# Scores of both units of a row tile in one block: four row tiles of 32 rows in place of two of 64, every second slot, in a two layer cross attention kernel

## The chip, the cores and the metric

The kernel runs on one core of one Trainium2 chip. The metric is the device time of one execution in microseconds (us). TensorE does the matmuls and writes PSUM, VectorE and ScalarE read PSUM, GpSimd and SyncE serve the rest, and DMA queues move data.

## The reference, cut to what matters

Two cross attention layers follow each other on `x` (4 batches of 2048 rows of 512) against one context (4 batches of 77 rows of 512). Each layer has 16 heads of 32.

```python
# layer 0
xn = layernorm(x, gamma_x, beta_x);  fn = layernorm(ctx, gamma_f, beta_f)
q, k, v = xn @ Wq, fn @ Wk, fn @ Wv              # 16 heads of 32
w = softmax(q k^T / sqrt(32))                    # 77 keys
x = x + w v
# layer 1
Q, K, V = x @ Wq.T + bq, ctx @ Wk.T + bk, ctx @ Wv.T + bv
context = softmax(Q K^T / sqrt(32)) V
y = context @ W_o.T + b_o + x
out = (y - mean(y)) / sqrt(var(y) + eps) * ln_gamma + ln_beta
```

## The kernel before, in words

**Tiles.** Rows go in 16 blocks of 512, four row tiles of 128 each. A row tile has two units per layer: unit u is tile `u // 2`, heads 0 to 7 or 8 to 15 (`u % 2`, the half). So a layer of a block has 8 units, and the kernel has 256.

**Rounds and slots.** A software pipeline runs in rounds `m` from -1 to 17. A round has 16 slots, written (layer, u): (0, 0) to (0, 7) for layer 0 of block m, (1, 0) to (1, 7) for layer 1 of block m - 1. Every engine has its own list of the same slots, in program order, and semaphores tie them. In slot u:

- TensorE makes the scores of unit u + 2 (`make_scores`), then the slot's misc work (`do_misc`), then weighs the values of unit u - 1 into the single bank `heads_out` (`weigh_values`).
- VectorE finds the top of each head of unit u + 1 (`find_top`), takes the low part of the misc item of place 0 of the slot before, subtracts the top into `prob` (`subtract_top`), inverts the denominators of unit u - 2 (`invert`), takes the misc item of place 1 of the slot before, and writes unit u - 2 divided (`norm_heads`). In half of the slots LayerNorm statistics follow.
- ScalarE takes the high part of misc items and makes two exponents of unit u + 1, one rounded to f16 (`parts[HI]`), one in f32 in place. GpSimd makes their difference (`low_part`, `parts[LO]`) and other elementwise work.
- SyncE issues two transposing DMAs per unit (`probT <- part`), and loads, copies and stores of rows. Each fourth block the keys and values of the next batch are loaded into `k_now` and `v_now`.

**Precision.** Each matmul of the reference is three, high by high, high by low, low by high: f16 pairs for scores and values, fp32r pairs for projections.

**Misc work.** `plan` puts it into the slots: qa0 to qa3 are layer 0's query projections of a later block, qb0 to qb3 layer 1's, wo0 to wo3 the output projection (12 matmuls of 512 columns each), zT, xT and cT are transposes of a row tile (4 matmuls each). Two names in a slot are interleaved, the transposes in the middle of the projection. The steady plan:

```python
plan = {(0, 0): ("cT2", "qb2"), (0, 1): (None, "qb3"), (0, 2): ("zT0", "wo1"), (0, 3): ("zT1", "cT3"),
        (0, 4): ("zT2", "wo2"), (0, 5): ("zT3", "wo3"), (0, 6): (None, "qa0"), (0, 7): (None, "qa1"),
        (1, 0): (None, "qa2"), (1, 1): (None, "qa3"), (1, 2): ("xT0", "xT1"), (1, 3): (None, "xT2"),
        (1, 4): ("cT0", "xT3"), (1, 5): (None, "wo0"), (1, 6): ("cT1", "qb0"), (1, 7): (None, "qb1")}
```

Misc items take three PSUM banks in turn, in the order place 0, place 1 of each slot, so an item waits until VectorE has taken the one three before it. `wo` waits for its `cT`, and the first `qa` and `qb` for the fourth `zT` and `xT`.

**Scores.** `k_now` holds, for each 128 rows of the key dimension (four heads), a block diagonal: head r of the four on rows 32 r to 32 r + 31 and columns 77 r to 77 r + 76, zeros elsewhere. A unit has two such groups (`g`). Each is multiplied in two row tiles of 64 rows (two heads, 154 columns), each row tile writing a PSUM bank of its own; a unit has 12 matmuls. `scores` is four banks, two for each half, so that the two units of a tile alternate. A unit's scores wait for `s_sub` at n - 2, the subtraction of the unit two before.

**Semaphores that the change touches:** `s_scores` (units whose scores are made), `s_sub` (units subtracted), `s_low` (misc items taken). `by_rows` and `by_heads` are the access patterns with which ScalarE and GpSimd put the order of `prob` into the order of `parts`.

Of the kernel before, what the change touches and what calls it, by code (L numbers as in the profile page):

```python
# [13 lines left out]
P = 128  # L14
HI, LO = 0, 1
# [26 lines left out]
def build(nc, x, ctx_in, ctxT_in, wq0, wk0, wv0, gx, bx, gf, bf, w1T, bq1, bk1, bv1, woT, bo, lng, lnb, out):  # L42
    B, T, D = x.shape
    C = ctx_in.shape[1]
    H = 16
    HD = D // H
# [4 lines left out]
    PER_BATCH = T // ROWS  # L51
    UNITS = 2 * TILES
    GH = P // HD
    GK = GH * C
# [11 lines left out]
    for j in range(CH):  # L66
        a, b = P * j // C, min(-(-min(P * (j + 1), UK) // C), UK // C)
# [6 lines left out]
    def is_int(n, top):  # L74

        return isinstance(n, int) and n <= top
# [46 lines left out]
    MISC = Order(items_of_round, where, FIRST)  # L123
# [21 lines left out]
    def unit(layer, b, u):  # L145

        if layer == 0:
            return u + 1 if isinstance(b, int) and b == 0 else b * (2 * UNITS) + (u + 1 - UNITS)
        return b * (2 * UNITS) + (u + 1 + (UNITS if isinstance(b, int) and b == BLOCKS - 1 else 2 * UNITS))
# [9 lines left out]
    def unit_at(m, layer, u):  # L159

        if u < 0:
            at = (1, m - 2, u + UNITS) if layer == 0 else (0, m, u + UNITS)
        elif u < UNITS:
            at = (layer, m - layer, u)
        else:
            at = (1, m - 1, u - UNITS) if layer == 0 else (0, m + 1, u - UNITS)
        return at if exists(at[1]) else None

    ctx = ExitStack()
    with ctx:  # L170
        def sb(name, shape, dt=F32):
            return ctx.enter_context(nc.sbuf_tensor(name, shape, dt))

        def sem(name):
            return ctx.enter_context(nc.semaphore(name))
# [3 lines left out]
        scores = ctx.enter_context(nc.psum_tensor("scores", [P, 2, 2, 512], F32))  # L179
# [11 lines left out]
        k_now = [sb(f"k_now{l}", [P, 2, H // GH, GK], F16) for l in range(2)]  # L191
# [16 lines left out]
        prob = [prob_all[:, i * UK:(i + 1) * UK] for i in range(2)]  # L208
        parts = [[sb(f"part{i}{s}", [P, UP], F16) for s in range(2)] for i in range(2)]
        probT = [[sb(f"probT{i}{s}", [P, CH, P], F16) for s in range(TURNS)] for i in range(2)]  # L210
        top = sb("top", [P, 2, 8])
# [21 lines left out]
        s_low = sem("low_taken")  # L233
        s_scores = sem("scores_made")
        s_top = sem("top_found")
        s_sub = sem("top_subtracted")
# [17 lines left out]
        s_k = [sem(f"keys_ready{l}") for l in range(2)]  # L254
# [61 lines left out]
        def key_bank(g):  # L316
            return scores[:, g // 2, g % 2, :]

        def value_bank(b):
            return (misc[:, 0, :], misc[:, 1, :], misc[:, 2, :], heads_out[:])[b]  # L320
# [3 lines left out]

        def by_rows(a):

            return a.rearrange("p (r g c) -> p r g c", r=2, g=2)

        def by_heads(a):

            return a.rearrange("p (g r c) -> p r g c", r=2, g=2)

        block = ctx.enter_context(nc.Block())

# [182 lines left out]
        def _(pool):  # L517
# [71 lines left out]
            def low_part(layer, b, u):  # L589

                n = unit(layer, b, u)
                pool.wait_ge(s_exp, n)
                before = turns(layer, b, u - 2)
                if not is_int(before, 0):
                    pool.wait_ge(s_turned[LO][(u - 2) % TURNS], before * 16)
                pool.tensor_tensor(by_heads(parts[LO][u % 2][:, 0:UK]), by_rows(prob[u % 2]),  # L596
                                   by_heads(parts[HI][u % 2][:, 0:UK]), ALU.subtract).then_inc(s_plow, 1)
# [81 lines left out]
        def _(pe):  # L679
            pe.wait_ge(s_id, 2)  # L680
            for q, l in enumerate(LAYERS):
# [7 lines left out]
                if q == 0:  # L689

                    pe.wait_ge(s_cz, B)
                    for k in range(KC):
                        for b in range(B):
                            mm = pe.transpose(value_bank(k)[:, b * C:(b + 1) * C], zc[0:C, b, k * P:(k + 1) * P],
                                              ident[0:C, 0:C])
# [3 lines left out]
                for b in range(B):  # L699
# [4 lines left out]
                    n = 0  # L704
                    for k in range(KC):
                        for i, j in ((HI, HI), (HI, LO), (LO, HI)):
                            mm = pe.matmul(value_bank(b)[0:C, :], fT[l][i][:, k, b * C:(b + 1) * C], wv[j][:, k, :],
                                           start=(n == 0), stop=(n == 3 * KC - 1))
# [17 lines left out]
            def second_query_bias():  # L726

                pe.wait_ge(s_bo, 16)
                pe.wait_ge(s_wraw[1], 16 * 3)
                for g in range(KC):  # L730
                    for k in range(KC):
                        mm = pe.matmul(key_bank(3)[:, g:g + 1], w_raw[1][:, k, g * P:(g + 1) * P],
                                       cols[:, BO, k:k + 1], start=(k == 0), stop=(k == KC - 1))
                    mm.then_inc(s_bias1, 1)
# [53 lines left out]

            def make_scores(layer, b, u):

                t, half = u // 2, u % 2
                n = unit(layer, b, u)
                if u < 2:
                    pe.wait_ge(s_low, MISC.done("qb" if layer else "qa", 2 * u + 1, b))
                    if u == 0:
                        pe.wait_ge(s_k[layer], (b // PER_BATCH) * (16 * GH) + 16 * GH)
                if not is_int(n, 2):
                    pe.wait_ge(s_sub, n - 2)
                elif u == 1:
                    pe.wait_ge(s_bq1, 1)  # L800
                q = qT[layer]
                for g in range(2):
                    for n, (i, j) in enumerate(((HI, HI), (HI, LO), (LO, HI))):
                        for r in range(2):
                            rows, cs = slice(r * 64, (r + 1) * 64), slice(r * 2 * C, (r + 1) * 2 * C)
                            mm = pe.matmul(scores[:, half, r, g * 2 * C:(g + 1) * 2 * C],  # L806
                                           q[i][rows, 2 * half + g, t * P:(t + 1) * P],
                                           k_now[layer][rows, j, 2 * half + g, cs], start=(n == 0), stop=(n == 2),
                                           skip_group_check=True)
                mm.then_inc(s_scores, 1)  # L810

            def weigh_values(layer, b, u):
                n = unit(layer, b, u)
                if not is_int(n, 1):
                    pe.wait_ge(s_norm, n - 1)
                if u == 0:
                    pe.wait_ge(s_v[layer], (b // PER_BATCH) * 16 + 16)
                half, y = u % 2, heads_out

                for i in (HI, LO):  # L820
                    pe.wait_ge(s_turned[i][u % TURNS], turns(layer, b, u) * 16)
                for c, (h0, h1, s) in enumerate(spans):
                    for i, j in ((HI, HI), (HI, LO), (LO, HI)):
                        mm = pe.matmul(y[:, h0 * VW:h1 * VW], probT[i][u % TURNS][:, c, :],  # L824
                                       vnow(layer, j, half, s, h1 - h0),
                                       start=(c == 0 and i == HI and j == HI),
                                       stop=(c == CH - 1 and i == LO), skip_group_check=True)
                mm.then_inc(s_pv, 1)

            def round_(m, odd):  # L830
                for layer in range(2):
                    for u in range(UNITS):
                        last, after_next = (unit_at(m, layer, u + i) for i in (-1, 2))
                        if after_next:
                            make_scores(*after_next)
                        do_misc(m, odd, layer, u, 1, midway=lambda: do_misc(m, odd, layer, u, 0))
                        if is_int(m, -1) and (layer, u) == (1, 3):
                            second_query_bias()
                        if last:
                            weigh_values(*last)  # L840

            for m in range(FIRST, BLOCKS + 2):
                round_(m, m % 2)
# [146 lines left out]
        def _(dve):  # L990
# [136 lines left out]
                dve.bn_aggr(mv2[:, t, :], stat2[:, t, :]).then_inc(s_stat2, 1)  # L1127

            def seen_scores(u):
                return scores[:, u % 2, :, 0:GK].rearrange("p g (h c) -> p g h c", c=C), \  # L1130
                    top[:, u % 2, :].rearrange("p (g h) -> p g h", g=2)

            def find_top(layer, b, u):

                s, mx = seen_scores(u)
                dve.wait_ge(s_scores, unit(layer, b, u))
                dve.tensor_reduce(mx, s, AX.X, ALU.max).then_inc(s_top, 1)  # L1137

            def subtract_top(layer, b, u):
                n = unit(layer, b, u)  # L1140
                s, mx = seen_scores(u)
                dve.wait_ge(s_top, n)
                if not is_int(n, 2):
                    dve.wait_ge(s_plow, n - 2)
                dve.tensor_tensor(prob[u % 2].rearrange("p (g h c) -> p g h c", g=2, c=C), s,  # L1145
                                  mx.unsqueeze(3).to_broadcast([P, 2, GH, C]),
                                  ALU.subtract).then_inc(s_sub, 1)

            y = heads_out[:, 0:8 * VW].rearrange("p (h v) -> p h v", v=VW)
# [76 lines left out]
            for t in range(1, TILES):  # L1226
                n = 2 * TILES * (BLOCKS - 1) + 2 * t
                r = zc[:, t, :]
# [41 lines left out]
```

## Time and profile before

| | |
|---|---|
| median of 3 runs | 1133.63 us (1130.73 to 1137.61) |
| the profiled execution | 1132.53 us, span 1130.8 us |
| mean granted TensorE clock | 0.966 of 2.4 GHz |
| busy: TensorE, its weight loads | 90%, 71% |
| busy: VectorE, GpSimd, ScalarE | 79%, 64%, 56% |
| DMA | 154.75 MB, mean 137 GB/s |

The span runs from the first to the last instruction of the profiled execution. In the rows PE is TensorE, PEld its weight loads, DVE VectorE, ACT ScalarE, POOL GpSimd, SPq SyncE's queue. "<-" in brackets names what ended an idle time. L12 is line 12 of the kernel before. A matmul's recorded duration includes its way through the array, so that durations of neighbours overlap; its pace is read from starts, or from the chain's pieces.

### The profile page before, as it was taken

Reading aid. Unit: us, or ns where it says so; the run is one execution under the profiler, and the core shown is the slowest. Engines: PE = TensorE matmul, PEld = TensorE weight load, DVE = VectorE, ACT = ScalarE, POOL = GpSimd, SP = SyncE. Lnnn points to the kernel's source line nnn. Section 1 sums busy time; section 2 is a strip of 40 time slices with the busy share of each in tenths; the row PEclk is TensorE's granted clock in tenths of the full one; section 3 lists DMA queues with packets and bytes.
Section 4 is the critical chain, followed back from the end, with each engine's and each line's share of the span. In section 5 each row is a group of like instructions: output and inputs, shape, how many; then the busy total and the mean of one; then the engine's idle time right before and its main releaser. Section 6 shows DMA issues by size and latency. Waiting matters only on the chain.

```text
span 1130.8 us, 27304 instructions
## 1 busy us (share of the span) xinstructions
PE 1018.9 (90%) x10256; PEld 808.1 (71%) x10256; DVE 893.6 (79%) x1860; ACT 632.5 (56%) x991; POOL 722.8 (64%) x977
## 2 busy tenths in 40 slices
PE   5983989999899999999899999999999999998975
PEld 4772767777677777777777777777777777776764
DVE  5855578888878888888888888888888888888675
ACT  3534355656555655656565656566566656565442
POOL 4205355686758577685768586776767685867664
PEclk9976899999989999999999999999999999999888
DMA  7637367575756778585766677584757587565533
GB/s 258 205 91 158 102 135 145 101 172 102 160 122 144 139 139 168 107 167 99 165 127 160 123 158 147 117 163 108 176 110 164 112 170 136 120 127 99 112 81 85
DMA packets 394403, 154.75 MB, mean 137 GB/s; under 512 B 362733, under 2 KB 363245, under 8 KB 394273
## 3 DMA queue, kind: packets, MB, share of 16 engines
q1 hardware_dynamic: 394273, 153.02, 64.0%
q8 instruction: 82, 1.34, 0.5%
q14 instruction: 48, 0.39, 0.1%
HBM read 29.69 MB, written 21.32 MB: 45 GB/s over the span
## 4 chain that ended last, share of the span: by engine, by line
PE 67%; DVE 10%; DMA 7%; ACT 5%; issue 4%; POOL 3%; SPq 2%; POOLq 0%; DVEq 0%; ACTq 0%
PE misc L673 33%; PE misc L784 14%; PE heads_out L824 9%; PE scores L806 7%; DMA probT<-part 5%; PE misc L770 4%; DVE prob L1145 2%; ACT part L942 1%; DVE top L1137 1%; DVE xT L1117 1%; DMA xin<-xnew 1%; DVE zc L1107 1%; DVE stat L1122 1%; ACT xT L925 1%; ACT prob L943 1%
## 5 line engine op out<-in xcount | busy, mean ns | idle before, releaser
L596 POOL TENSOR_TENSOR part<-prob,part 128x616 f16<-128x616 f32 x256 | 337.4, 1318 | 299.6 <-ACT prob L943 286.0
L673 PE MATMUL misc<-xT,w_q 128*128 128x512 f32 x1536 | 402.1, 408 | 4.0 <-DVE xT L1117 3.9
L673 PEld LDWEIGHTS misc<-xT,w_q 128*128 128x128 f32 x1536 | 280.6, 191 | 74.2 <-DVE xT L1117 4.9
L942 ACT ACTIVATE part<-prob 128x616 f16<-128x616 f32 x256 | 182.7, 714 | 194.8 <-DVE prob L1145 142.2
L824 PEld LDWEIGHTS heads_out<-v_now,probT 128*128 128x128 f16 x3840 | 161.9, 99 | 118.3 <-issue 75.6
L824 PE MATMUL heads_out<-v_now,probT 128*128 128x66 f16 (+1 forms) x3840 | 190.5, 203 | 57.9 <-DMA probT<-part 28.8
L784 PE MATMUL misc<-w_o,cT 128*128 128x512 f32 x768 | 208.8, 412 | 16.8 <-DVE xT L1117 9.2
L1145 DVE TENSOR_TENSOR prob<-scores,top 128x616 f32<-128x616 f32 x256 | 203.4, 795 | 8.3 <-POOL part L596 3.7
L923 ACT ACTIVATE q_all<-misc,cols 128x512 f16<-128x512 f32 x128 | 88.1, 688 | 209.2 <-PE misc L673 209.2
L1137 DVE TENSOR_REDUCE top<-scores 128x8 f32<-128x616 f32 x256 | 199.3, 779 | 0.9 <-PE scores L806 0.9
L943 ACT ACTIVATE prob<-prob 128x616 f32<-128x616 f32 x256 | 180.1, 703 | 0.0
L784 PEld LDWEIGHTS misc<-w_o,cT 128*128 128x128 f32 x768 | 138.9, 192 | 51.6 <-DVE xT L1117 11.7
L806 PE MATMUL scores<-k_now,q_all 64*128 64x154 f16 x3072 | 150.8, 232 | 4.0 <-DVE prob L1145 4.0
L1154 DVE RECIPROCAL rden<-heads_out 128x8 f32<-128x8 f32 x256 | 52.0, 203 | 118.0 <-PE heads_out L824 117.9
L806 PEld LDWEIGHTS scores<-k_now,q_all 64*128 64x128 f16 x3072 | 100.7, 95 | 20.3 <-DVE prob L1145 5.1
L1114 DVE SCALAR_TENSOR_TENSOR q_all<-misc,cols,q_all 128x512 f16<-128x512 f32 x128 | 95.6, 747 | 16.5 <-ACT q_all L923 16.5
L1117 DVE TENSOR_TENSOR xT<-misc,xT 128x512 fp32r<-128x512 f32 x128 | 85.7, 671 | 26.5 <-ACT xT L925 24.7
L574 POOL TENSOR_TENSOR x<-x,xin 128x512 f32<-128x512 f32 x64 | 82.1, 1282 | 10.6 <-DVE x L1163 10.6
L585 POOL TENSOR_TENSOR zc<-zc,rows_bc 128x512 f32<-128x512 f32 x61 | 78.3, 1284 | 5.5 <-ACT zc L932 5.5
L587 POOL TENSOR_TENSOR zc<-zc,rows_bc 128x512 f32<-128x512 f32 x61 | 78.3, 1284 | 4.8
L532 POOL TENSOR_TENSOR rstd<-rstd,minus_half 128x1 f32<-128x1 f32 (+1 forms) x129 | 74.5, 577 | 10.1
L925 ACT ACTIVATE xT<-misc 128x512 fp32r<-128x512 f32 x128 | 74.5, 584 | 9.1 <-PE misc L770 9.1
(89 smaller groups left out, 911.3 us busy)
## 6 DMA issues: line engine op xcount, KB each, us to landing
xnew<-x SPq DMA_DIRECT2D x64, 256.0 KB, 3.0
xin<-xnew SPq DMA_DIRECT2D x64, 256.0 KB, 2.6
result<-zc SPq DMA_DIRECT2D x64, 256.0 KB, 3.3
probT<-part SPq DMA_TRANSPOSE x512, 2.7
value_images<-v_now SPq DMA_DIRECT2D x2, 1584.0 KB, 7.9
v_now<-value_images SPq DMA_DIRECT2D x8, 396.0 KB, 3.6
x<-w_turned SPq DMA_DIRECT2D x3, 1024.0 KB, 6.7
k_now<-k_all SPq DMA_DIRECT2D x32, 38.5 KB, 2.2
```

The lines of the kernel that those rows point to most:

```text
L596: pool.tensor_tensor(by_heads(parts[LO][u % 2][:, 0:UK]), by_rows(prob[u % 2]), by_heads(parts[HI][u % 2][:, 0:UK]), ALU.subtract).then_in ...
L673: mm = pe.matmul(dst, w[a][:, k, g * P:(g + 1) * P], act[b][:, k, :], start=(n == 0), stop=(n == 3 * KC - 1))
L784: mm = pe.matmul(bank, cT[i][:, k, t * P:(t + 1) * P], w_o[j][:, k, :], start=(n == 0), stop=(n == 3 * KC - 1))
L806: mm = pe.matmul(scores[:, half, r, g * 2 * C:(g + 1) * 2 * C], q[i][rows, 2 * half + g, t * P:(t + 1) * P], k_now[layer][rows, j, 2 * hal ...
L824: mm = pe.matmul(y[:, h0 * VW:h1 * VW], probT[i][u % TURNS][:, c, :], vnow(layer, j, half, s, h1 - h0), start=(c == 0 and i == HI and j == ...
L923: act.activation(dst, src, ACT.Identity, bias=cols[:, bias_col[kind], t:t + 1]).then_inc(s_high, 1)
L942: act.activation(by_heads(parts[HI][u % 2][:, 0:UK]), by_rows(p), ACT.Exp).then_inc(s_phigh, 1)
L943: act.activation(p, p, ACT.Exp).then_inc(s_exp, 1)
L1114: dve.scalar_tensor_tensor(dst, src, cols[:, bias_col[kind], t:t + 1], high, ALU.add, ALU.subtract).then_inc(s_low, 1)
L1117: dve.tensor_tensor(dst, src, high.bitcast(F32), ALU.subtract).then_inc(s_low, 1)
L1137: dve.tensor_reduce(mx, s, AX.X, ALU.max).then_inc(s_top, 1)
L1145: dve.tensor_tensor(prob[u % 2].rearrange("p (g h c) -> p g h c", g=2, c=C), s, mx.unsqueeze(3).to_broadcast([P, 2, GH, C]), ALU.subtract) ...
```

## The change

A tile's scores are made at once, in every second slot. `make_scores` is called for even u alone and makes units u and u + 1, with `s_scores` raised by two. Each head is a matmul of its own: 32 rows, 77 columns, in four row tiles, row tile r writing bank r. That is 48 matmuls for a tile. Bank r now holds head r of each group of four, for both units, so `find_top` and `subtract_top` read all four banks (two heads in each), `prob` has the order (head in the group, group), and `by_rows` and `by_heads` run over four and two. The block waits for `s_sub` at n - 1, the unit just before, and for all four tiles' queries at u = 0. In the slot it now stands behind the misc work, ahead of the value weighting.

```diff
-            return a.rearrange("p (r g c) -> p r g c", r=2, g=2)      # by_rows; by_heads likewise
+            return a.rearrange("p (r g c) -> p r g c", r=GH, g=2)
...
             def make_scores(layer, b, u):
-                t, half = u // 2, u % 2
+                t = u // 2
                 n = unit(layer, b, u)
-                if u < 2:
-                    pe.wait_ge(s_low, MISC.done("qb" if layer else "qa", 2 * u + 1, b))
-                    if u == 0:
-                        pe.wait_ge(s_k[layer], (b // PER_BATCH) * (16 * GH) + 16 * GH)
-                if not is_int(n, 2):
-                    pe.wait_ge(s_sub, n - 2)
-                elif u == 1:
+                if u == 0:
+                    pe.wait_ge(s_low, MISC.done("qb" if layer else "qa", 3, b))
+                    pe.wait_ge(s_k[layer], (b // PER_BATCH) * (16 * GH) + 16 * GH)
+                if is_int(n, 1):
                     pe.wait_ge(s_bq1, 1)
+                else:
+                    pe.wait_ge(s_sub, n - 1)
                 q = qT[layer]
-                for g in range(2):
-                    for n, (i, j) in enumerate(((HI, HI), (HI, LO), (LO, HI))):
-                        for r in range(2):
-                            rows, cs = slice(r * 64, (r + 1) * 64), slice(r * 2 * C, (r + 1) * 2 * C)
-                            mm = pe.matmul(scores[:, half, r, g * 2 * C:(g + 1) * 2 * C],
-                                           q[i][rows, 2 * half + g, t * P:(t + 1) * P],
-                                           k_now[layer][rows, j, 2 * half + g, cs], start=(n == 0), stop=(n == 2),
-                                           skip_group_check=True)
-                mm.then_inc(s_scores, 1)
+                for half in range(2):
+                    for g in range(2):
+                        f = 2 * half + g
+                        for n, (i, j) in enumerate(((HI, HI), (HI, LO), (LO, HI))):
+                            for r in range(GH):
+                                rows = slice(r * HD, (r + 1) * HD)
+                                mm = pe.matmul(key_bank(r)[:, f * C:(f + 1) * C], q[i][rows, f, t * P:(t + 1) * P],
+                                               k_now[layer][rows, j, f, r * C:(r + 1) * C], start=(n == 0),
+                                               stop=(n == 2), skip_group_check=True)
+                mm.then_inc(s_scores, 2)
...
                         last, after_next = (unit_at(m, layer, u + i) for i in (-1, 2))
-                        if after_next:
-                            make_scores(*after_next)
                         do_misc(m, odd, layer, u, 1, midway=lambda: do_misc(m, odd, layer, u, 0))
                         if is_int(m, -1) and (layer, u) == (1, 3):
                             second_query_bias()
+                        if after_next and u % 2 == 0:
+                            make_scores(*after_next)
                         if last:
                             weigh_values(*last)
...
             def seen_scores(u):
-                return scores[:, u % 2, :, 0:GK].rearrange("p g (h c) -> p g h c", c=C), \
-                    top[:, u % 2, :].rearrange("p (g h) -> p g h", g=2)
+                half = u % 2
+                banks = scores[:].rearrange("p a b c -> p (a b) c")[:, :, half * 2 * C:(half + 1) * 2 * C]
+                return banks.rearrange("p r (g c) -> p r g c", c=C), \
+                    top[:, half, :].rearrange("p (r g) -> p r g", g=2)
...
-                dve.tensor_tensor(prob[u % 2].rearrange("p (g h c) -> p g h c", g=2, c=C), s,
-                                  mx.unsqueeze(3).to_broadcast([P, 2, GH, C]),
+                dve.tensor_tensor(prob[u % 2].rearrange("p (r g c) -> p r g c", g=2, c=C), s,
+                                  mx.unsqueeze(3).to_broadcast([P, GH, 2, C]),
                                   ALU.subtract).then_inc(s_sub, 1)
```

## Rows read from the trace of the kernel before

**Rows 1.** The page, busy us, share of the span, instructions:

```profile
PE 1018.9 (90%) x10256; PEld 808.1 (71%) x10256; DVE 893.6 (79%) x1860; ACT 632.5 (56%) x991; POOL 722.8 (64%) x977
```

**Rows 2.** The page, the chain that ended last, shares by engine:

```profile
PE 67%; DVE 10%; DMA 7%; ACT 5%; issue 4%; POOL 3%; SPq 2%; POOLq 0%; DVEq 0%; ACTq 0%
```

**Rows 3.** The chain piece by piece: start us, length us, what:

```profile
480.15 0.57 PE heads_out L824 x15
480.72 0.51 PE scores L806 x12
481.23 2.97 PE misc L673 x12
```

**Rows 4.** Timeline of TensorE, slots (0, 2) to (0, 6): start us, length us:

```profile
586.12 0.57 PE L806 MATMUL scores<-k_now,q_all 64*128 64x154 f16 x12
...
590.62 0.57 PE L806 MATMUL scores<-k_now,q_all 64*128 64x154 f16 x12
...
593.98 1.67 PE L784 MATMUL misc<-w_o,cT 128*128 128x512 f32 x6 [0.70 <-DVE xT L1117]
...
597.98 0.57 PE L806 MATMUL scores<-k_now,q_all 64*128 64x154 f16 x12
```

**Rows 5.** Timeline of VectorE, slots (0, 3) and (0, 4):

```profile
589.38 0.69 DVE L1117 TENSOR_TENSOR xT<-misc,xT 128x512 fp32r<-128x512 f32 x1 [0.42 <-ACT xT L925]
589.99 0.79 DVE L1145 TENSOR_TENSOR prob<-scores,top 128x616 f32<-128x616 f32 x1
...
590.85 0.65 DVE L1107 TENSOR_TENSOR zc<-misc,x 128x512 f32<-128x512 f32 x1
591.41 0.41 DVE L1163 TENSOR_TENSOR x<-heads_out,rden 128x256 f32<-128x256 f32 x1
591.74 0.68 DVE L1122 BATCH_NORM_STATS2 stat<-zc 128x6 f32<-128x512 f32 x1
...
592.56 0.77 DVE L1137 TENSOR_REDUCE top<-scores 128x8 f32<-128x616 f32 x1
593.24 0.68 DVE L1117 TENSOR_TENSOR xT<-misc,xT 128x512 fp32r<-128x512 f32 x1
```

**Rows 6.** Timeline of TensorE, the eight transposes of slot (1, 2), round by round:

```profile
240.28 1.09 PE L770 MATMUL misc<-ident,x 128*128 128x128 f32 x8
302.17 1.09 PE L770 MATMUL misc<-ident,x 128*128 128x128 f32 x8
368.69 1.09 PE L770 MATMUL misc<-ident,x 128*128 128x128 f32 x8
...
993.37 1.09 PE L770 MATMUL misc<-ident,x 128*128 128x128 f32 x8
```

**Rows 7.** Line 806 from 500.80 to 500.910 and to 501.255: counts, ns min/median/max:

```profile
L806 PE MATMUL scores<-k_now,q_all x2: 238/238/238, 500.9 to 500.9; 64*128 64x154 f16 x2
...
L806 PE MATMUL scores<-k_now,q_all x12: 224/227/238, 500.9 to 501.3; 64*128 64x154 f16 x12
```

**Rows 8.** Line 824 from 500.20 to 500.260 and to 500.320:

```profile
L824 PE MATMUL heads_out<-v_now,probT x1: 192/192/192, 500.3 to 500.3; 128*128 128x66 f16 x1
...
L824 PE MATMUL heads_out<-v_now,probT x3: 192/193/194, 500.3 to 500.3; 128*128 128x66 f16 x3
```

**Rows 9.** TensorE in slots (1, 4), (1, 5): timeline, then busy us, granted clock, DMA:

```profile
311.00 1.16 PE L824 MATMUL heads_out<-v_now,probT 128*128 128x66 f16 x15 [2.67 <-DMA probT<-part]
...
313.07 4.89 PE L784 MATMUL misc<-w_o,cT 128*128 128x512 f32 x12
...
311.00:312.00 1.00, 1.00 (x15) 0.50 0.90 195
```

**Rows 10.** Groups by line and shape: count, busy us, mean ns, idle before:

```profile
L1137 DVE TENSOR_REDUCE top<-scores 128x8 f32<-128x616 f32 x256 | 199.3, 779 | 0.9 <-PE scores L806 0.9
...
L942 ACT ACTIVATE part<-prob 128x616 f16<-128x616 f32 x256 | 182.7, 714 | 194.8 <-DVE prob L1145 142.2 <-DMA probT<-part 50.7
L943 ACT ACTIVATE prob<-prob 128x616 f32<-128x616 f32 x256 | 180.1, 703 | 0.0
```

More of the change, by code:

```diff
@@ L325, in by_rows @@
         def by_rows(a):
-            return a.rearrange("p (r g c) -> p r g c", r=2, g=2)
+            return a.rearrange("p (r g c) -> p r g c", r=GH, g=2)
         def by_heads(a):
-            return a.rearrange("p (g r c) -> p r g c", r=2, g=2)
+            return a.rearrange("p (g r c) -> p r g c", r=GH, g=2)
         block = ctx.enter_context(nc.Block())
```

## The prediction

> **What bounds the kernel now.** I read the page first. TensorE is busy for 90% of the span and VectorE for 79% [rows 1], and the chain that ended last runs through TensorE for 67% of the span [rows 2]. So TensorE sets most of the time, but a busy share doesn't say where. I then read the chain piece by piece over one round (16 slots; a slot serves one unit) [rows 3]. Where TensorE binds, a slot is three pieces end to end: value weighting 0.57 us (0.65 to 0.66 from its start to the next start), scores 0.51 us, and one projection 2.97 us, together 4.05 us. The scores are an eighth of the slot, and all of it lies on the chain there.
>
> It isn't so in every slot. The stretch from (0, 2) to (0, 4) shows it [rows 4]: in slot (0, 3) TensorE has only two transposes, and in (0, 4) it idles 0.70 us until VectorE has copied `xT`, which frees the bank it wants. VectorE works there without a gap that matters [rows 5]. A second such stretch is (1, 2) to (1, 5), where TensorE has eight transposes and then four. The x8 transposes mark the rounds: one without a wait takes 61.89 us (240.28 to 302.17), and the twelve from 240.28 to 993.37 take 753.09, a mean of 62.76 [rows 6]. My two readings of the slots: ten of sixteen are bound by TensorE, six by VectorE and what follows it. The change must be costed in each kind.
>
> **The arithmetic of the new scores.** Before, a tile's two units take 24 matmuls of 64 rows and 154 columns, in two row tiles, and half of each key block is zeros. Now it is 48 of 32 rows and 77 columns, in four row tiles. What sets their pace? Of a block, 2 matmuls had started by 500.910 and all 12 by 501.255 [rows 7]: five steps of two in 0.345 us, 69 ns a pair, and 154 columns at the granted 2.4 GHz are 64 ns. So the row tiles run side by side and the columns set the pace. Lower bound for the new form: 12 groups of four, 77 columns or 32 ns each and 4 ns between, 0.43 us, plus the 0.10 us by which a block now exceeds its pairs (0.51 less 6 x 0.069): 0.53 us. Upper bound: weight loads or starts that can't go side by side across four row tiles. The nearest rows are of the value weighting, one load and one matmul of all 128 rows at a time: 15 in 0.57 us of chain, and 30 ns apart (1 started by 500.260, 3 by 500.320) for 66 columns [rows 3, 8]. 48 at 30 ns, and the 0.10, would be 1.54 us. I take 0.53, since two tiles already show no such price. Against 2 x 0.51 us before, a tile saves 0.49 us of TensorE; with eight tiles in a round that is 3.9 us, with 128 tiles 63 us, if nothing else changed.
>
> The Trainium skill (TensorE: Matmul & The Clock Gate, LDWEIGHTS) speaks against the change: it says a load's time goes by its columns, so a load of 32 rows costs as much as one of 128, and it gives columns over 1.2 GHz, for 128 columns an estimate of 107 ns. This trace disagrees with the figure for f16, 30 ns apart [rows 8]; taken singly, 48 loads of it would be 5.1 us a tile. That the count of loads doubles while their work halves is the part of the rule that stays a threat.
>
> **What the move does.** This is the term I expect to decide. All four banks now hold a pair of units, so scores aren't double buffered any more: one wait for `s_sub` at n - 1 where there was n - 2, and the block stands behind the slot's misc work instead of at its start. For odd units that is early. For even units it is late: before, VectorE found them made about 2 us and more ahead (the block of slot (0, 3) started at 590.62, and its `find_top` at 592.56) [rows 4, 5]. Now VectorE can begin `find_top` only at slot start + 2.89 + 0.53 + 0.09 us = 3.5 us (3.96 us with four transposes in the slot, 3.34 for 2.89). Queued behind it, in order, are the copies of the slot before, `subtract_top`, `invert` and `norm_heads`; and TensorE's next weighting waits for `norm_heads`, its next misc for the copies.
>
> I walked a round with start to start distances on VectorE [rows 5]: `find_top` 0.81 (its 779 ns and a gap [rows 10]; 0.69 before a copy), transposed copy 0.61, `subtract_top` and `invert` 0.84 together (0.86 here), second copy 0.56 (0.67 for a query), `norm_heads` 0.33 (ready after 0.41), statistics 0.82. TensorE, start to start too: projection 2.89, four transposes 0.45 to 0.49, weighting 0.65 (the chain's 2.97 and 0.57 are the same 3.54), scores 0.53; 0.06 to 0.09 for a wakeup.
>
> In a TensorE-bound pair of slots nothing waits: (1, 0) and (1, 1), 8.10 us, become 7.61. `norm_heads` ends at 6.3 us, wanted at 7.0. Four such pairs save 2.0 us a round.
>
> From (0, 2) to (0, 5), counting from the start of (0, 2): `find_top` starts at 3.34 + 0.53 + 0.09 = 3.96 and `norm_heads` ends at 3.96 + 0.69 + 0.61 + 0.84 + 0.56 + 0.41 = 7.07. TensorE had finished (0, 3)'s transposes by 4.52 + 0.93 = 5.45, so the weighting waits to 7.15 and the slot ends at 7.80. VectorE, after its statistics, starts the next `find_top` at 7.07 - 0.08 + 0.82 = 7.81, copies `zT1` from 8.50 to 9.18, and wo2, which wants that bank, starts at 9.24: its 3.34, then 0.53 and 0.65, end (0, 4) at 13.76. The next `find_top` is again held to 9.24 + 3.96 = 13.20, the copy of `zT2` ends at 14.57, wo3 waits for it, and (0, 5) ends at 18.62. Before, the four slots took 4.50 us, then 7.36 for two, then about 4.51 again, 16.37 in all [rows 4]. Loss 2.25 us.
>
> From (1, 2) to (1, 5), from the start of (1, 2): its transposes end at 0.93, the new scores wait for `subtract_top` to 1.07, and the weighting waits for `norm_heads` to 2.24: slot end 2.89. The next `find_top` starts at 2.08, `norm_heads` ends at 5.31, slot end 6.04; then at 7.85, slot end 8.58. The copy of `cT0` ends at 9.41 and wo0 starts at 9.54: slot end 13.08. Before, a round without DMA waits leaves 12.15 us for these four slots (61.89 less 16.37, less two pairs of 8.10 and two of 8.58, which have one or two blocks of transposes beside the projections). Loss 0.9 us.
>
> Sum of a round: -2.0 + 2.25 + 0.95 = +1.2 us. About 15 rounds of the span have this shape: +18 us. In the first and the last round TensorE waits for VectorE and for turned probabilities either way; I put them at nothing, within 3 us.
>
> **Clock and DMA.** Longer idling of TensorE has a second price. In the round that began at 302.17, after 2.67 us of waiting for turned probabilities, the granted clock fell from 1.00 to 0.50, and wo0 (2.97 us elsewhere) took 4.89 [rows 9]; that round lasted 66.52 [rows 6]. My walk puts 2.0 us of idling before one weighting of that same stretch, in every round, and the deadline of two units' turning comes 0.4 to 1.0 us sooner after their `subtract_top`. I add 0.4 us a round, 6 us: half the 0.9 us by which the mean round exceeds the clean one [rows 6].
>
> **What costs nothing.** `find_top` and `subtract_top` read the same 616 values over four banks, not two; its 779 ns stay [rows 10]. On ScalarE the rearranged exponent costs 714 ns against 703 in order [rows 10], so twice as many runs cost some 11 ns more, under 44% idle; GpSimd's low part, rearranged the same way, is on an engine 36% idle [rows 1]. Key reloads on SyncE's queue wait for a count that comes a slot earlier, so nothing behind them is late by it. The wait for all four query tiles is met slots ahead: qa3 stands in (1, 1), its scores in (1, 6).
>
> **The forecast.** +24 us on the profiled execution's own 1132.5 gives 1156.5; the median of the runs is 1.1 higher: 1157 us. A measurement of this kernel tells about 0.5%, 5.7 us, from no change.
>
> **Rivals.** (A) The forecast: the late hand-over costs more than the columns save. 1135 to 1185 us; chance 0.52. (B) Four row tiles don't load or start side by side. Every 0.1 us on a block costs 128 x 0.1 = 13 us, since the block is now ahead of `find_top` as well. At 17 ns a matmul (0.92 us a block) it is 1207 us, at the 30 of rows 8 (1.54 us) 1286. For it: no row has four tiles. Against: rows 7. Chance 0.19. The Trainium skill (same page, Wait — 56ns, not 53.3ns?) has a floor of about 25 ns between any two matmul starts; by it a block would be 1.3 us, an estimate of 1256 us, and the two starts within one step of rows 7 speak against it across row tiles. (C) The clock falls in every round in (1, 3) to (1, 5): 15 x 1.9 us in place of the 6, 1180 us; chance 0.10. (D) The other side: VectorE catches up. The place is its wait in `find_top` at odd slots; if the two bound stretches lose less than the 2.0 us that the four free pairs save, the kernel is faster. It would need the later `find_top` to be paid out of idling that VectorE already has, as it is elsewhere; with both stretches at no loss, 1133.6 - 15 x 2.0 = 1104 us. Some idling is there: 0.42 us before a copy in that very stretch [rows 5]. Chance 0.14. (E) The terms cancel, 1128 to 1139: 0.05.
>
> Chances, with A's lower edge: faster 0.14, the same 0.12, slower 0.74. The range reaches down into E and up into B: 1130 to 1212 us. A's own is 1137 to 1180.
>
> **What would show it.** Right: a score block of about 0.53 us on the chain, pairs of TensorE-bound slots near 7.6 us, VectorE waiting for `scores` in odd slots where it never did (now 0.9 us in all [rows 10]), and the weighting in (0, 3) waiting for `norm_heads` by 1.7 us. The steady round is near 64 us. Wrong in the first term if a score block is over 0.65 us; wrong in the second if rounds are under 62 us with blocks of 0.53.

## The result: 4.8% slower, and the profile after

The changed kernel takes 1189.46 us (median of 4 runs, 1185.8 to 1191.66) against 1134.38 us, a ratio of 1.048 with a 95% interval of 1.0445 to 1.0512. It is slower, as forecast, but by 55 us where 24 were forecast. The profiled execution has a span of 1187.0 us and a mean granted clock of 0.923, where it was 1130.8 us and 0.966.

The page and the groups by line and shape (count, busy us, mean ns, idle before it and what ended it) of the changed kernel, to be read against [rows 1, 2, 10]:

```profile
PE 993.2 (84%) x13328; PEld 787.9 (66%) x13328; DVE 884.0 (74%) x1860; ACT 640.1 (54%) x991; POOL 721.2 (61%) x977
...
PE 55%; DVE 11%; POOL 10%; ACT 8%; DMA 7%; issue 6%; SPq 4%; POOLq 0%; ACTq 0%; DVEq 0%
...
L784 PE MATMUL misc<-w_o,cT 128*128 128x512 f32 x768 | 230.9, 446 | 45.2 <-DVE xT L1117 29.7 <-DVE cT L1117 15.3
L1139 DVE TENSOR_REDUCE top<-scores 128x8 f32<-128x616 f32 x256 | 201.6, 788 | 180.5 <-PE scores L807 180.5
L807 PE MATMUL scores<-k_now,q_all 32*128 32x77 f16 x6144 | 83.7, 203 | 11.0 <-DVE prob L1147 9.0 <-DVE cols L1218 0.3
```

TensorE has less to do, but only by 26 us (993 against 1019), where 128 blocks shorter by 0.49 us are 63; and it is on less of the chain (55% against 67%). VectorE's `find_top` (788 ns each, 779 before) now waits for scores for 180.5 us in all, where it had waited 0.9. And the output projection, which the change doesn't touch, has a mean matmul of 446 ns where the page before had 412. That last row is the one to stop at: matmuls that nothing in the code changed have become slower.

The rounds, by the same transposes as [rows 6]:

```profile
178.76 1.07 PE L770 MATMUL misc<-ident,x 128*128 128x128 f32 x8
242.48 1.07 PE L770 MATMUL misc<-ident,x 128*128 128x128 f32 x8
...
1047.22 1.07 PE L770 MATMUL misc<-ident,x 128*128 128x128 f32 x8
```

Thirteen rounds take 868.46 us, 66.80 each. Before, from 178.40, thirteen took 814.97, 62.69 each. The difference, 53.5 us, is all but the whole of the result; the first and the last rounds add 3 us or less.

The stretch from (0, 3) to (0, 6) in a round, TensorE's timeline, against [rows 4]:

```profile
211.79 0.61 PE L807 MATMUL scores<-k_now,q_all 32*128 32x77 f16 x48
212.33 0.73 PE L824 MATMUL heads_out<-v_now,probT 128*128 128x66 f16 x15
...
214.02 0.66 PE L770 MATMUL misc<-ident,zc 128*128 128x128 f32 x4 [0.49 <-DVE xT L1117]
215.73 0.72 PE L824 MATMUL heads_out<-v_now,probT 128*128 128x66 f16 x15 [1.05 <-DVE x L1165]
217.82 1.66 PE L784 MATMUL misc<-w_o,cT 128*128 128x512 f32 x6 [1.37 <-DVE xT L1117]
...
221.25 0.60 PE L807 MATMUL scores<-k_now,q_all 32*128 32x77 f16 x48
221.79 0.73 PE L824 MATMUL heads_out<-v_now,probT 128*128 128x66 f16 x15
223.36 1.66 PE L784 MATMUL misc<-w_o,cT 128*128 128x512 f32 x6 [0.84 <-DVE xT L1117]
...
226.70 0.73 PE L824 MATMUL heads_out<-v_now,probT 128*128 128x66 f16 x15
```

A block of 48 starts at 211.79 and the weighting behind it at 212.33: 0.54 us. Then four waits on VectorE in three slots (0.49, 1.05, 1.37, 0.84 us). The last three stand where the walk had put them; the first, ahead of the second transposes of (0, 3), it didn't have. The same place some five rounds later, timeline, then windows of 1 us (busy us, granted clock):

```profile
548.70 0.72 PE L824 MATMUL heads_out<-v_now,probT 128*128 128x66 f16 x15 [1.05 <-DVE x L1165]
550.79 2.93 PE L784 MATMUL misc<-w_o,cT 128*128 128x512 f32 x6 [1.37 <-DVE xT L1117]
...
551.00:552.00 1.00, 1.00 (x3) 0.50 0.31 65
552.00:553.00 1.00, 1.00 (x4) 0.50 1.25 186
```

These two waits are the same to a hundredth, but now the granted clock has fallen to 0.50 (1.2 GHz) and the first six matmuls of wo2 take 2.93 us in place of 1.66.

### The profile page after: what moved, and what is told of

Same layout as the page of the kernel before. It is cut to its first block, busy times and chain, and to the rows that moved or that the text cites. A ratio compares the mean times of both kernels' runs of the same rounds, so it can differ in the third digit from the quotient of the medians.

```text
span 1187.0 us, 33416 instructions
## 1 busy us (share of the span) xinstructions
PE 993.2 (84%) x13328; PEld 787.9 (66%) x13328; DVE 884.0 (74%) x1860; ACT 640.1 (54%) x991; POOL 721.2 (61%) x977
## 4 chain that ended last, share of the span: by engine, by line
PE 55%; DVE 11%; POOL 10%; ACT 8%; DMA 7%; issue 6%; SPq 4%; POOLq 0%; ACTq 0%; DVEq 0%
PE misc L673 23%; PE misc L784 17%; PE heads_out L824 6%; DMA probT<-part 5%; PE scores L807 4%; POOL part L596 4%; PE misc L770 4%; DVE prob L1147 3%; ACT part L942 3%; DVE xT L1117 2%; ACT prob L943 2%; DVE top L1139 2%; POOL x L574 1%; DMA xin<-xnew 1%; POOL zc L585 1%
## 5 line engine op out<-in xcount | busy, mean ns | idle before, releaser
L596 POOL TENSOR_TENSOR part<-prob,part 128x616 f16<-128x616 f32 x256 | 338.0, 1321 | 358.7 <-ACT prob L943 351.4
L942 ACT ACTIVATE part<-prob 128x616 f16<-128x616 f32 x256 | 186.5, 729 | 384.6 <-DVE prob L1147 306.5
L1139 DVE TENSOR_REDUCE top<-scores 128x8 f32<-128x616 f32 x256 | 201.6, 788 | 180.5 <-PE scores L807 180.5
L824 PE MATMUL heads_out<-v_now,probT 128*128 128x66 f16 (+1 forms) x3840 | 195.3, 206 | 96.9 <-DMA probT<-part 46.2
L784 PE MATMUL misc<-w_o,cT 128*128 128x512 f32 x768 | 230.9, 446 | 45.2 <-DVE xT L1117 29.7
L784 PEld LDWEIGHTS misc<-w_o,cT 128*128 128x128 f32 x768 | 154.1, 212 | 80.2 <-DVE xT L1117 32.9
L807 PEld LDWEIGHTS scores<-k_now,q_all 32*128 32x128 f16 x6144 | 66.3, 99 | 53.1 <-issue 37.9
L1114 DVE SCALAR_TENSOR_TENSOR q_all<-misc,cols,q_all 128x512 f16<-128x512 f32 x128 | 90.8, 710 | 12.0 <-ACT q_all L923 11.7
L807 PE MATMUL scores<-k_now,q_all 32*128 32x77 f16 x6144 | 83.7, 203 | 11.0 <-DVE prob L1147 9.0
```

What stands on the lines that cost most here:

```text
L784: mm = pe.matmul(bank, cT[i][:, k, t * P:(t + 1) * P], w_o[j][:, k, :], start=(n == 0), stop=(n == 3 * KC - 1))
L807: mm = pe.matmul(key_bank(r)[:, f * C:(f + 1) * C], q[i][rows, f, t * P:(t + 1) * P], k_now[layer][rows, j, f, r * C:(r + 1) * C], start=( ...
L942: act.activation(by_heads(parts[HI][u % 2][:, 0:UK]), by_rows(p), ACT.Exp).then_inc(s_phigh, 1)
L1114: dve.scalar_tensor_tensor(dst, src, cols[:, bias_col[kind], t:t + 1], high, ALU.add, ALU.subtract).then_inc(s_low, 1)
```

## The experiments

In the tables, half clock time is the length of the stretches in which the granted clock was 0.5, summed over the thirteen rounds (for each window of a fortieth of a round: its length, times one less its mean clock, times two). For the kernel before it is 10.2 us, for the changed one 92.2 us, of which TensorE was busy 84.1.

### Where the block stands: pair_early

```diff
+                        if after_next and u % 2 == 0:
+                            make_scores(*after_next)
                         do_misc(m, odd, layer, u, 1, midway=lambda: do_misc(m, odd, layer, u, 0))
-                        if after_next and u % 2 == 0:
-                            make_scores(*after_next)
```

> The changed kernel with one edit: the block of both units stands at the start of the even slots, ahead of the misc work. Theory 1 (the late hand-over is what costs): VectorE's wait for scores, 180 us in the changed kernel, falls under 40 us; in its place TensorE waits for the subtraction at the start of (0, 4) and (0, 6), some 2 us each a round; 1105 to 1140 us. Theory 2 (the price is the single buffering, the wait for the unit just before): that wait now stands three microseconds earlier in the slot, so 1189 us or more.

Measured: 1153.3 us, ratio to the kernel before 1.0132 (1.0099 to 1.0165). The wait of VectorE is gone, and a smaller one of TensorE stands in its place:

```profile
L1139 DVE TENSOR_REDUCE top<-scores 128x8 f32<-128x616 f32 x256 | 199.4, 779 | 5.5 <-PE scores L807 4.8
L807 PE MATMUL scores<-k_now,q_all 32*128 32x77 f16 x6144 | 84.4, 204 | 66.3 <-DVE prob L1147 66.0 <-DVE cols L1218 0.3
```

In slot (0, 4), by TensorE's timeline, it is 2 us, as the expectation said:

```profile
662.65 0.60 PE L807 MATMUL scores<-k_now,q_all 32*128 32x77 f16 x48 [2.08 <-DVE prob L1147]
```

So some 36 of the 55 us come from the block's place (39 by the ratios). In thirteen rounds it is 40 us, of which TensorE waits 25 less, and 15 are its own work, which takes less time since the clock falls less. The time missed the stated window by 13 us: the clock still fell (half clock time 68.4 us), which I had once more not priced. Single buffering does cost something, 66 us of waiting, but less than the late hand-over.

### The place alone, with two buffers: unit_late

```diff
-                        if after_next:
-                            make_scores(*after_next)
                         do_misc(m, odd, layer, u, 1, midway=lambda: do_misc(m, odd, layer, u, 0))
...
+                        if after_next:
+                            make_scores(*after_next)
```

> The kernel before with one edit: each unit's scores stand behind the slot's misc work. Row tiles of 64 rows, a block for each unit and two buffers are kept. Theory 1 (late hand-over): the two stretches lose as much as in the changed kernel or more and no columns are saved, 1220 to 1265 us, with VectorE waiting for scores by over 150 us. Theory 2 (single buffering): 1134 us within 1%.

Measured: 1222.43 us, ratio 1.0746 (1.071 to 1.0782). VectorE's `find_top` waits 232 us for scores, with both buffers in place:

```profile
L1137 DVE TENSOR_REDUCE top<-scores 128x8 f32<-128x616 f32 x256 | 203.5, 795 | 232.3 <-PE scores L806 232.2
```

Lateness alone makes the kernel 85 us slower than the 1137.46 us of the runs beside it. In thirteen rounds it is 83 us, of which TensorE waits 71 more and is busy 12 more. So the loss is mainly waiting, and the clock has a small part in it (half clock time is 27.2 us). Theory 2 falls: the wait on the unit just before isn't needed for the loss.

### The row tiles, in both places: pair_64rows and early_64rows

Both units in one block, with the changed kernel's waits, in the old form:

```diff
-                            for r in range(GH):
-                                rows = slice(r * HD, (r + 1) * HD)
-                                mm = pe.matmul(key_bank(r)[:, f * C:(f + 1) * C], ...)
+                            for r in range(2):
+                                rows, cs = slice(r * 64, (r + 1) * 64), slice(r * 2 * C, (r + 1) * 2 * C)
+                                mm = pe.matmul(scores[:, half, r, g * 2 * C:(g + 1) * 2 * C], ...)
```

> Both units at once at the changed kernel's place, with its waits, but in the old form: 24 matmuls of 64 rows and 154 columns. If the columns saved are worth what was said (0.49 us a tile, all of it on the path), it is 1189 + 63 = 1252 us, 1235 to 1265, with a block near 0.93 to 1.0 us. If the block's length is hidden behind other waits, under 1210.

> Both units at once at the start of the even slots, in the old form of 64 rows and 154 columns. Behind the misc work the old form cost 26 us more than the new one, for a block of 0.91 against 0.53 us (128 x 0.38 = 49 us). If the columns are worth more where VectorE doesn't wait for the block: 1153 + 35 to 50 = 1188 to 1203 us. If no more than there: 1170 to 1185.

Measured: 1215.73 us (ratio 1.0722, 1.0638 to 1.0805) behind the misc work, and 1194.15 us (1.052, 1.0481 to 1.056) at the start of the slot. The block in the first, TensorE's timeline:

```profile
583.85 0.97 PE L806 MATMUL scores<-k_now,q_all 64*128 64x154 f16 x24
584.76 0.73 PE L824 MATMUL heads_out<-v_now,probT 128*128 128x66 f16 x15
```

It is 0.91 us from start to start, less than the 2 x 0.51 of [rows 3]: putting two units together already saves some 0.1 us. I put that down to the change from one form of matmul to the next, which no run varies by itself. The row tiles themselves save 0.91 - 0.54 = 0.37 us a tile, 47 us in all if every block lay on the path. They are worth 26 us where VectorE waits for the block (against 1189.46) and 41 us where it doesn't (against 1153.3). I had expected 63 us in the first place, and the window was missed by 19 us; in the second the time fell into its window. The four row tiles are a gain by themselves. Starts within a block of the changed kernel confirm the pace, line 807 from 565.00 to 565.200, to 565.300, to 565.028 and to 565.430:

```profile
L807 PE MATMUL scores<-k_now,q_all x20: 191/196/205, 565.0 to 565.2; 32*128 32x77 f16 x20
...
L807 PE MATMUL scores<-k_now,q_all x32: 191/195/205, 565.0 to 565.3; 32*128 32x77 f16 x32
...
L807 PE MATMUL scores<-k_now,q_all x4: 203/204/205, 565.0 to 565.0; 32*128 32x77 f16 x4
...
L807 PE MATMUL scores<-k_now,q_all x48: 191/194/205, 565.0 to 565.4; 32*128 32x77 f16 x48
```

Twelve in 0.1 us are 33 ns for four. The last two lines are the counts by 565.028 and by 565.430: eleven steps of four in 0.402 us are 36.5 ns each, where 77 columns at 2.4 GHz are 32 and the prediction had 36.

### The clock by itself: pair_fill, fill_03, fill_13, fill_bound

These leave every block, hand-over and semaphore where it is and give TensorE something to do while it idles: matmuls of constants, into the bank that the slot's last transposes then overwrite.

```diff
+            def fill(m, layer, u):
+                return {(0, 3): 6, (1, 3): 8}.get((layer, u), 0) if 1 <= m < BLOCKS else 0
...
+                    for _ in range(fill(m, layer, u) if place == 1 else 0):
+                        pe.matmul(bank, w_q0[HI][:, 0, 0:P], w_q0[HI][:, 0, :], start=True, stop=True)
                     for k in range(KC):
                         mm = pe.transpose(bank[:, k * P:(k + 1) * P], src[:, t, k * P:(k + 1) * P], ident[:])
```

> The changed kernel with 6 matmuls of constants ahead of the last transposes in slot (0, 3) and 8 in (1, 3), in rounds 1 to 15, written into the bank that the transposes then overwrite; they add work, and the result is as before. Theory A (the granted clock's falls are a cost of their own, worth about half of the 54 us): half clock time falls from 109 us to under 60, and the time to 1155 to 1178 us. Theory B (the clock only goes with the idling, which is what costs): 1185 to 1195 us or, as work was added, more.

> The changed kernel with the 6 matmuls of constants in slot (0, 3) alone. By the clock theory 1170 to 1185 us, and with the other single fill's gain it adds up to about 22 us. If one stretch alone carries the clock's price, one of the two single fills gives all and the other nothing.

> The changed kernel with the 8 matmuls of constants in slot (1, 3) alone. Both stretches lost the clock, so by the clock theory each part of the fill gives back a part of the 22 us: 1170 to 1185 us, half clock time in the steady rounds between the 92 us of the changed kernel and the 27 us with both fills.

> The control in the place: the same 14 matmuls a round, put ahead of the transposes in the middle of slots (0, 0) and (1, 6), which TensorE binds. They keep no stretch busy in which TensorE idles. By the clock theory nothing is won, and up to 15 x 14 x 0.216 = 45 us is lost: 1205 to 1236 us, half clock time near 90 us. If the fill helped by something else than filling the idle stretches, it would help here too, below 1189.

| kernel | matmuls added a round | median us | ratio to before | half clock us |
|---|---|---|---|---|
| changed | none | 1189.46 | 1.0479 | 92.2 |
| fill_13 | 8 in (1, 3) | 1184.98 | 1.044 (1.0412 to 1.0469) | 64.9 |
| fill_03 | 6 in (0, 3) | 1171.94 | 1.0325 (1.0281 to 1.0369) | 64.9 |
| pair_fill | 14, in both | 1167.74 | 1.0258 (1.022 to 1.0296) | 27.3 |
| fill_bound | 14 in (0, 0), (1, 6) | 1235.94 | 1.0884 (1.0847 to 1.0921) | 88.7 |

The added matmuls take 3.4 us a round (six in 1.49 us, from 607.24 to 608.73 below, and eight in 1.91), more than the 0.216 us each that the expectation had. With them the kernel is 22 us faster (25 by the ratios). The two parts give 4.5 and 17.5 us and add up to the whole, and half clock time falls with them. In slots that TensorE binds, the same 14 matmuls leave half clock time about as it was and cost 46.5 us, nine tenths of the 51 that they take in fifteen rounds.

Each part also acts in its own stretch alone. In the changed kernel the clock fell in (0, 3) to (0, 5) in 11 of the thirteen rounds, and in (1, 3) to (1, 5) in 11. With the six matmuls in (0, 3) it fell in (0, 3) to (0, 5) in none and in the other stretch in 12; with the eight in (1, 3) it fell in (0, 3) to (0, 5) in 12 and in the other in 5. The place that cost 2.93 us reads like this in pair_fill, timeline and window:

```profile
607.24 1.66 PE L774 MATMUL misc<-w_q 128*128 128x512 f32 x6 [0.48 <-DVE xT L1123]
608.73 0.60 PE L776 MATMUL misc<-ident,zc 128*128 128x128 f32 x4
...
611.04 1.66 PE L790 MATMUL misc<-w_o,cT 128*128 128x512 f32 x6 [1.16 <-DVE xT L1123]
...
611.00:612.00 1.00, 0.96 (x4) 1.00 0.08 19
```

TensorE still waits 1.16 us there, and then runs at full clock. (The line numbers of this kernel are a few higher.) Theory B falls: it isn't the idling alone. fill_13 gives less than its half clock time would suggest, and its profile shows two reasons. Its added matmuls take 25 us in thirteen rounds and TensorE idles only 18 less, where in fill_03 it is 19 and 19. And TensorE's other work gets only 12 us shorter, in fill_03 17. In single rounds of that stretch TensorE, now at full clock, has to wait for turned probabilities instead (1.61 us ahead of 517.55 in fill_13).

### Towards a version that beats both: pair_placed, placed_fill, before_fill

The block by slot: at the start in four even slots of eight, in the middle of the misc work in the other four, where VectorE's subtraction comes later.

```diff
+                        place = {(0, 4): 1, (0, 6): 1, (1, 0): 1, (1, 2): 1}.get((layer, u), 0) if after_next and u % 2 == 0 else None
+                        if place == 0:
+                            make_scores(*after_next)
+                        def middle():
+                            do_misc(m, odd, layer, u, 0)
+                            if place == 1:
+                                make_scores(*after_next)
+                        do_misc(m, odd, layer, u, 1, midway=middle)
```

> The changed kernel with the block of both units placed by slot: ahead of the misc work, but in the middle of it in (0, 4), (0, 6), (1, 0) and (1, 2), where the block at the start of the slot had to wait for the subtraction (2.08, 0.28, 0.22 and 0.21 us in one round). If those waits are what is left of the single buffering's price, the time falls from 1153 to between 1105 and 1135 us, below the kernel before at its lower end. If the price is elsewhere (clock, turning DMAs), it stays at 1140 to 1155.

> The same, with matmuls of constants ahead of the last transposes in (0, 3), (1, 3) and (1, 4) (3, 6 and 4 of them), in rounds 1 to 15. Theory A (the clock's falls cost time of their own): 8 to 25 us less than without them, half clock time under 90 us. Theory B (they only go with the idling): the same as without them within 4 us, or more by up to 15 x 13 x 0.22 = 43 us if the added work lies on the path.

> The control: the kernel before with the same 13 matmuls of constants a round. It had only some 14 us of half clock time in its steady part, so that Theory A expects little to win: 1125 to 1142 us. If the fill helps by something other than the clock, it helps here as much as elsewhere, 15 us or more.

Measured: pair_placed 1132.72 us, ratio 0.9961 (0.9934 to 0.9988), within 0.7% of the kernel before; placed_fill 1116.58 us, ratio 0.9829 (0.9795 to 0.9864), 1.7% faster than the kernel before and the fastest of all; before_fill 1129.8 us, ratio 0.9947 (0.9929 to 0.9964). Half clock time: 71.7, 6.8 and 3.4 us. So the fill is worth 16 us where the clock fell often. Of the 6 us that it gives the kernel before, where the clock fell in two rounds of thirteen, the profile shows nothing: the mean round is 62.69 us with and without it, and the two profiled executions are 1.1 us apart. They stay unexplained, and they are less than half of the 15 us that a gain by something other than the clock was to show. In placed_fill a round without other disturbance takes 60.3 us, against 61.9 before. The page, and (0, 4) of a round:

```profile
PE 999.7 (90%) x13520; PEld 798.3 (72%) x13520; DVE 896.8 (81%) x1860; ACT 638.0 (57%) x991; POOL 721.5 (65%) x977
...
640.74 1.65 PE L790 MATMUL misc<-w_o,cT 128*128 128x512 f32 x6 [1.14 <-DVE xT L1130]
...
642.76 0.61 PE L813 MATMUL scores<-k_now,q_all 32*128 32x77 f16 x48
```

The block stands between the halves of wo2 and doesn't wait; 1.14 us of waiting for the bank of `zT1` are left, which is VectorE's pace there. The full 3 us a round that the shorter blocks could give (8 x 0.37, or 3.8 against two blocks of 0.51) are therefore collected by half at most.

## Why the prediction failed on size and not on direction

**The arithmetic of the new scores: right.** A block was forecast at 0.53 us and is 0.54. Rival B is out: four row tiles run side by side, loads and all. The Trainium skill (TensorE: Matmul & The Clock Gate, Wait — 56ns, not 53.3ns?) has a floor of about 25 ns between matmul starts. Across row tiles it doesn't hold in this trace: 12 starts in 0.1 us are 8 ns apart.

**What the move does: right, also in the places.** VectorE waits for scores, the pair (1, 0) and (1, 1) was to take 7.61 us and takes 7.49 (569.54 to 577.03 in the changed kernel's timeline). In (0, 3) the weighting was to wait 1.7 us and waits 1.05, with 0.49 ahead of the transposes before it; wo2 was to wait 1.44 and waits 1.37; wo3 was to wait 0.87 and waits 0.84. From the start of (0, 2) to that of (0, 6) the forecast was 18.62 us; a round at full clock there has 18.87 (208.39 to 226.70 + 0.56). The walk's whole round was 61.89 + 1.2 = 63.1 us. The six rounds of pair_fill in which the clock never fell take 63.3 to 64.5 us; the mean round of the changed kernel is 66.80, where the prediction had said near 64.

**Clock and DMA: this step failed.** I had put the longer idling at 0.4 us a round, 6 us in all, by halving the excess that the rounds before happened to have. Of the 53.5 us in thirteen rounds, 16 are the walk's; some 38 are left for this term, seven times the 5 us that it has in them. The fill shows 22 us of it directly, net of any harm that the added work did. The row of a single fall [rows 9] had its price, 1.9 us on one projection, and I knew from the walk that two stretches a round would idle; the third rival had even priced a fall a round at 1180 us. Two mistakes met: I thought of the fall as an accident of the rounds with a long DMA wait, and I looked for it in one stretch, (1, 3) to (1, 5). It came in both, 11 times each. At 1.9 us, 22 falls would have been 42 us, near to what was lost. No single wait in (0, 3) and (0, 4) is longer than 1.4 us, where [rows 9] had 2.67, but between two of them stands only the weighting, 0.7 us from 215.73 to its recorded end. Ten of the thirteen rounds have 6.8 us or more of half clock time, against one before.

**How the term divides** can be read from TensorE's busy time over the thirteen rounds, before and after (length, busy us, granted clock, DMA):

```profile
178.40:993.37 814.97, 774.53 (x8115) 0.99 0.68 139
...
178.76:1047.22 868.46, 758.27 (x10613) 0.95 0.66 130
```

TensorE idles 40.4 us before and 110.2 after, 69.8 more. The walk has 1.2 us a round more in all and 3.9 less work, so 5.1 us a round more idling, 66 us: its waiting is right to 4 us. But its work was to shrink by 51 us and shrinks by 16. The missing 34 us are nearly the whole of the 38, and half clock accounts for them: half of the 84.1 us in which TensorE was busy at that clock is 42, against 5 at most before. So the waiting was forecast well, and what failed was the price of the clock.

Waits for turned probabilities have grown inside the idling. Over these rounds TensorE waited for them 9.3 us before and 18.6 after, the longest 3.8 us. TensorE's timeline has one of them in (1, 3):

```profile
583.83 0.72 PE L824 MATMUL heads_out<-v_now,probT 128*128 128x66 f16 x15 [3.34 <-DMA probT<-part]
```

The prediction named a cause for them, a subtraction that comes later against its weighting; no run tests it. They are 9 us more, and other waits came out smaller than the walk had them. Taking the falls away doesn't give back the full 34 us: pair_fill still has 27 us of half clock time, and where TensorE works faster it can meet another wait.

**Rivals.** C is nearest: the clock falls in every round, at 1180 us. It had one stretch and not two; the second, (0, 3) to (0, 5), is worth 17.5 us by fill_03. D's mechanism exists, but needs another placement: pair_placed got back what the stretches lost and came out within 0.7%, no more.

**What costs nothing** did cost next to nothing: `find_top` 788 ns against 779, the rearranged exponent 729 against 714, the low part on GpSimd 1321 against 1318.

## What to carry to other kernels

A faster block can lose by where it stands: before making an engine's work shorter, ask when its consumer starts, and price the move by walking both engines through the slots, the short ones above all. Then price the idling that the move makes a second time, for the clock: count the stretches in which TensorE would do little, wherever they are and whatever the wait is for, and take the price of one fall from a row that shows it, for every such stretch in every round. Afterwards split the engine's time into busy and idle: here the idling came out as forecast, and the work that nobody had changed had grown. If such a stretch can't be closed, useless matmuls in it can be cheaper than leaving it idle; in a stretch that TensorE binds they cost their full time.

## What the runs showed of the hardware that wasn't expected

Going from one form of matmul to another on the path seems to cost some 0.1 us each time: two blocks of 12 took 2 x 0.51 us, one of 24 took 0.91, and a weighting takes 0.66 us from start to start ahead of scores and 0.56 ahead of misc work (212.33 to 212.89). That the form is the reason is a reading; no run varies it alone. Short idle times with one weighting between them (1.05 and 1.37 us) can make the granted clock fall as a single wait of 2.67 us did [rows 9]. They did so in 11 rounds of thirteen and left it alone in two, the first among them, so it isn't certain in any one round. Six matmuls ahead of that stretch prevented it in all thirteen; eight in (1, 3) brought the falls of the other stretch from 11 to 5.
